# Zeros and scales of each kind of int4 unit in columns of their own, their transfer issued ahead of the wait for the packed weights' place

**Trace summary.** The page is one execution under the profiler, slowest core; times in us unless marked ns, Lnnn a source line. Parts: engine busy times, 40 slices in busy tenths (PEclk is TensorE's granted clock), DMA queues, the critical chain, the costliest instruction groups (busy, mean ns, idle before and its releaser), DMA issues.

```text
span 3329.9 us, 57577 instructions
## 1 busy us (share of the span) xinstructions
PE 2929.2 (88%) x21696; PEld 2176.2 (65%) x21696; DVE 2151.4 (65%) x2763; ACT 1337.3 (40%) x1533; POOL 134.2 (4%) x208
## 2 busy tenths in 40 slices
PE   2777887889999879988989998898998888999988
PEld 2544555556666568655878765687865587876677
DVE  6555455568888779879678769785987967030121
ACT  3323223247567335547316427533553732011120
POOL 1000000000000000000000000000000000000000
PEclk8888999989999989999999999999999999999999
DMA  7455655643343533242532342344324153232212
GB/s 249 159 191 194 231 219 203 234 174 143 138 184 104 234 146 129 93 180 81 219 150 111 128 178 94 123 194 174 125 90 187 69 214 147 96 128 103 103 70 86
DMA packets 72540, 505.70 MB, mean 152 GB/s; under 512 B 6752, under 2 KB 11360, under 8 KB 38048
## 3 DMA queue, kind: packets, MB, share of 16 engines
q1 hardware_dynamic: 49376, 384.34, 30.7%
q0 software_dynamic: 22976, 118.77, 9.1%
HBM read 384.32 MB, written 118.76 MB: 151 GB/s over the span
## 4 chain that ended last, share of the span: by engine, by line
PE 32%; issue 28%; DVE 22%; DMA 13%; ACT 3%; POOL 1%; SPq 0%; DVEq 0%; ACTq 0%; POOLq 0%
PE psum L1175 30%; DMA search_rows<-in_sd 6%; DMA search_rows<-s_dram 2%; DVE search_rows L918 2%; DVE rows L836 2%; DVE rows L837 2%; DMA rows<-in_qg 2%; PE psum L1166 2%; DVE transposed L766 1%; DVE junk L923 1%; DMA m_dram<-search_rows 1%; DVE weights L792 1%; DMA rows<-in_wg_a 1%; DVE candidates L896 1%; ACT transposed L527 1%
## 5 line engine op out<-in xcount | busy, mean ns | idle before, releaser
L1175 PE MATMUL psum<-weights,transposed 128*128 128x256 f16 (+3 forms) x20736 | 2783.7, 297 | 213.6 <-ACT y_rows L570 126.0
L1175 PEld LDWEIGHTS psum<-weights,transposed 128*128 128x128 f16 (+2 forms) x20736 | 2038.4, 99 | 951.9 <-issue 158.5
L561 ACT ACTIVATE junk<-search_rows,candidates 128x2752 uint8<-128x2752 f32 x252 | 650.3, 2581 | 118.8 <-DVE candidates L874 63.2
L883 DVE TENSOR_SCALAR_CACHE_REDUCE junk<-search_rows,candidates 128x2752 uint8<-128x2752 f32 x162 | 498.7, 3079 | 6.4 <-DVE candidates L896 0.6
L657 ACT ACTIVATE y_rows<-psum,h_unscales 128x256 f32<-128x256 f32 x128 | 60.5, 474 | 584.8 <-PE psum L1175 584.3
L883 DVE TENSOR_SCALAR_CACHE_REDUCE search_rows<-search_rows,candidates 128x2752 bf16<-128x2752 bf16 x90 | 277.1, 3079 | 3.9 <-DVE candidates L896 0.7
L766 DVE TENSOR_TENSOR transposed<-psum,transposed 128x1024 f16<-128x1024 f32 (+1 forms) x128 | 144.8, 1154 | 181.9 <-ACT transposed L527 181.5
L1166 PE MATMUL psum<-ident,rows 128*128 128x128 f32 (+1 forms) x832 | 128.4, 308 | 103.1 <-DVE transposed L766 87.5
L570 ACT ACTIVATE y_rows<-psum,unscales 128x344 f32<-128x344 f32 x256 | 130.3, 541 | 217.1 <-PE psum L1175 211.9
L576 ACT ACTIVATE rows<-rows,scales 128x2752 f16<-128x2752 f32 (+1 forms) x32 | 83.6, 2611 | 324.9 <-DVE rows L837 255.0
L1083 DVE SCALAR_TENSOR_TENSOR rows<-psum,unscales,rows 128x344 f32<-128x344 f32 x128 | 72.8, 573 | 202.3 <-PE psum L1175 202.3
(11 more groups left out here) (90 smaller groups left out, 1204.2 us busy)
## 6 DMA issues: line engine op xcount, KB each, us to landing
weights<-wd_dram SPq DMA_DIRECT2D x32, 2816.0 KB, 10.0
weights<-wgu_dram SPq DMA_DIRECT2D x32, 2752.0 KB, 9.8
search_rows<-s_dram SPq DMA_DIRECT2D x32, 1376.0 KB, 5.9
wd_dram<-rows POOLq DMA_DIRECT2D x16, 1408.0 KB, 5.2
s_dram<-y_rows POOLq DMA_DIRECT2D x32, 688.0 KB, 8.4
wgu_dram<-rows POOLq DMA_DIRECT2D x16, 1376.0 KB, 9.4
u_dram<-y_rows POOLq DMA_DIRECT2D x32, 688.0 KB, 3.9
rows<-u_dram SPq DMA_DIRECT2D x16, 1376.0 KB, 8.4
```

Source lines behind the costliest of these rows:

```text
L561: nc.scalar.activation(JUNK[:, 1, 0:I], a_row[0], ACT.Sign, scale=-1.0, bias=cand[:, 0:1].bitcast(FP32), accum_out=cnt[:, 0:1]).then_inc(a ...
L883: second = step.add(nc.vector.tensor_scalar(upper_junk if top else JUNK[:, 0, 0:I], upper if top else a_row[1], cand[:, 1:2].bitcast(FP32) ...
L1175: last = nc.tensor.matmul(PS[:, 4 + bank, 0:width], lhs(hx, kb, m), rhs(hw, kb, m), start=n == 0, stop=n == 3 * blocks - 1)
```

**Old kernel.**

- median of 3 runs: 3332.91 us (3328.71 to 3333.34)
- the profiled execution, its span: 3329.9 us
- TensorE busy: 2929.2 us (88%)
- VectorE busy: 2151.4 us (65%)
- ScalarE busy: 1337.3 us (40%)
- idle of VectorE ahead of L836: 122.4 us, 120.2 of them until the down units' scales landed
- mean granted TensorE clock: 0.954

**Reference program.**

```python
x = x + ln(attn(ln(x)));  x = x + ln(ffn(ln(x)))
# first layer
s = silu(x @ w_gate.T);  s[the k = I/2 smallest |s| of each row] = 0
y = (s * (x @ w_up.T)) @ w_down.T
# second layer: every weight comes from packed int4, two to an int32
hi = W_q >> 4 & 15;  lo = W_q & 15
w = (stack(hi, lo) - zero[:, :, None]) * scale[:, :, None]     # groups of 64
y = (silu(x @ Wg.T) * (x @ Wu.T)) @ Wd.T
```

**Modification.** For each kind of unit the zeros and scales get columns of their own in `search_rows` (beginning at 0, 344 and 688) and a semaphore of their own. SyncE issues their two transfers before it waits for the packed weights' place, and so ahead of the packed weights; before, they came behind that wait and behind the packed weights.

```diff
--- before.py
+++ after.py
@@ -179,7 +179,7 @@
         lo_done = sems("lo_done", 2)
         chunk_full = sem("chunk_full")
         split_hi, split_lo = sem("split_hi"), sem("split_lo")
-        unit_full, unit_zs = sem("unit_full"), sem("unit_zs")
+        unit_full, unit_zs = sem("unit_full"), [sem(f"unit_zs{k}") for k in range(3)]
         w_ready = sem("w_ready")
         u_hi, u_lo = sem("unit_hi"), sem("unit_lo")
         u_stored = sem("unit_stored")
@@ -284,15 +284,16 @@
 
             def unit(n, src, c, width, zeros_scales=None):
 
+                if zeros_scales:
+
+                    z, s, rep, cols, at, full = zeros_scales
+                    for k, a in ((0, z), (1, s)):
+                        sp.dma_start(a_row[k][:, at:at + cols], a[c].unsqueeze(1).to_broadcast([P // rep, rep, cols]))\
+                            .then_inc(full, 16)
                 sp.wait_ge(w_ready if zeros_scales else u_lo, n + 1)
                 alone(sp)
                 dst = raw(1, width).bitcast(INT32) if zeros_scales else raw(1, width)
                 sp.dma_start(dst, src[c]).then_inc(unit_full, 16)
-                if zeros_scales:
-                    z, s, rep, cols = zeros_scales
-                    for k, a in ((0, z), (1, s)):
-                        sp.dma_start(a_row[k][:, 0:cols], a[c].unsqueeze(1).to_broadcast([P // rep, rep, cols]))\
-                            .then_inc(unit_zs, 16)
 
             def for_magnitudes(i, ph, k):
                 src, n = (wu_a, KB * CW) if ph == 0 else (wd_a, IB * UW)
@@ -304,7 +305,7 @@
                 with sp.Fori(0, 4) as i:
                     chunk(i, ph)
                     for k, (q, z, s, rep, cols, _) in enumerate(UNITS):
-                        unit(i * 3 + (12 * ph + k), q, i + 4 * ph, q.shape[-1], (z, s, rep, cols))
+                        unit(i * 3 + (12 * ph + k), q, i + 4 * ph, q.shape[-1], (z, s, rep, cols, k * CW, unit_zs[k]))
                         if k != 2:
                             for_magnitudes(i, ph, k)
 
@@ -817,7 +818,7 @@
                 split_low(j, j, raw(j, KB * CW), AG)
             dve.wait_ge(split_lo, 4)
 
-            def dequantise(n, k, width, blocks):
+            def dequantise(n, k, width, blocks, loaded):
 
                 q = raw(1, blocks * width).bitcast(INT32).rearrange("p (j n) -> p j n", j=blocks)
                 w = raw(3, 2 * blocks * width)
@@ -826,12 +827,12 @@
                 dve.wait_ge(unit_full, n * 16 + 16)
                 nc.vector.tensor_scalar(wi[:, :, 0, :], q, 4, 15, ALU.logical_shift_right, ALU.bitwise_and)
                 then(nc.vector.tensor_scalar(wi[:, :, 1, :], q, 15, None, ALU.bitwise_and))
-                dve.wait_ge(unit_zs, n * 32 + 32)
+                dve.wait_ge(unit_zs[k], loaded)
                 if k < 2:
-                    z, s = (a_row[d][:, 0:width].unsqueeze(1).to_broadcast([P, 2 * blocks, width]) for d in range(2))
+                    z, s = (a_row[d][:, k * CW:k * CW + width].unsqueeze(1).to_broadcast([P, 2 * blocks, width]) for d in range(2))
                     w4, wi = (a.rearrange("p j e n -> p (j e) n") for a in (w4, wi))
                 else:
-                    z, s = (a_row[d][:, 0:blocks * width].rearrange("p (j n) -> p j n", j=blocks).unsqueeze(2)
+                    z, s = (a_row[d][:, k * CW:k * CW + blocks * width].rearrange("p (j n) -> p j n", j=blocks).unsqueeze(2)
                             .to_broadcast([P, blocks, 2, width]) for d in range(2))
                 then(nc.vector.tensor_tensor(w4, wi, z, ALU.subtract))
                 nc.vector.tensor_tensor(w4, w4, s, ALU.mult).then_inc(w_ready, 1)
@@ -851,7 +852,8 @@
                     for k, (_, _, _, _, _, mi) in enumerate(UNITS):
                         n = i * 3 + (12 * ph + k)
                         dve.wait_ge(u_lo, n + 1)
-                        w = dequantise(n, k, CW if k < 2 else UW, KB // 2 if k < 2 else JB)
+                        w = dequantise(n, k, CW if k < 2 else UW, KB // 2 if k < 2 else JB,
+                                       i * 32 + (128 * ph + 32))
                         unit_low(n, w, mi)
                     split_low(i + 4 * (ph + 1), i, raw(0, KB * CW), AG if ph == 0 else AU)
                     step.leave(kept, 4)
```

**Predicted.** VectorE's dequantisation and the transfers feeding it, not TensorE, were taken to bound the eight rounds. Down unit -1 to +1.5 us and gate unit +1.2 summed to about +1.3 a round, +10 us: 3343 us, 8 in 10 between 3300 and 3368.

**After the run.** The edit cost 1.2% of the run time.

The changed kernel took 3373.16 us (median of 4 runs, 3366.89 to 3376.28) against 3333.12 us before (3328.71 to 3333.67): a ratio of 1.0119, 95% interval 1.0104 to 1.0133, so 40 us slower. The prediction was 3343 us, with an upper end of 3368. Its direction was right and its size was not.

A forecast was written before the change was run, and what follows sets the result against it.

The forecast's parts named there:

- What the early issue was worth: Down unit's zeros and scales: issued some 8.6 us sooner, estimated to bring only 2 to 3 us.
- What was exposed: Down unit: packed weights wait behind zeros and scales, so both nibble operations stand exposed, +3.3 us a round.
- The gate unit: Gate unit: nothing comes earlier, packed weights follow 0.35 MB of zeros and scales, estimated +1.2 us a round.
- The sum: Eight rounds of three units: about +1.3 us a round, eight times +10 us; up unit stays hidden.
- The other side: Down unit: packed weights not held back, 14.97 us wait largely vanishes, up to 100 us less, near 3235; faster overall 0.32.

**Why the forecast of a small loss had the right sign and the wrong size.**

**The main cause.** Each round's down unit has 1.44 MB of zeros and scales, read as 4 rows of which each is sent to 32 partitions. The traces show such a transfer on about a quarter of the 16 transfer engines: 0.2 busy at about 105 GB/s, where full slices show 0.9 and about 430. In the trace before, the packets of such a stretch took 25.1% of the engines' time, four of 16, at 26 GB/s for each, where a full slice gives 27. The change put the packed weights behind it in SyncE's queue. They then landed 26.0 us after their issue instead of about 6, and the two nibble operations (3.2 us), which had been done under the wait for the scales, came behind the wait. That cost 3.4 us in each of eight rounds. With only the down unit's order changed the kernel took 26 us more than before; with the changed kernel's packed weights of the down unit moved to ScalarE's queue, they landed in 9.7 us and 25 of the 40 us came back.

**What the early issue was worth.** The forecast held that issuing zeros and scales 8.6 us sooner saves 2 to 3 us a round, although it had itself read that the few engines carrying them were busy from 358 to 390 us without a gap. This is the step that failed: the saving was nil. From the issue of the magnitudes' load, the transfer just ahead of them, to the landing of the last of the down unit's transfers it took 34.2 us before, 34.4 us after and 34.3 us with the packed weights on ScalarE's queue, in the mean of the eight rounds. The same work lies on those engines in each order, the magnitudes' load, the stores, zeros, scales and packed weights, and in these three the order only picked which landed last. With the zeros and scales from 16 rows instead of 4 the low stretch was gone, the down unit's subtraction came 15 us sooner in its round than in the changed kernel and the kernel took 3262.9 us (one run); so the quarter of the engines was the limit, and not the moment of the issue.

The forecast's figures didn't fit each other here: 3.3 us exposed less 2 to 3 us saved is +0.3 to +1.3 us a round for the down unit, where it wrote -1 to +1.5 and carried about +0.1 into its sum. With the saving at nil its own sum would have been 4.5 us a round, 36 us, near what was measured.

The Trainium skill (DMA: Bandwidth & Descriptors, Why a DMA increments its semaphore by 16 and not by 1) states that a transfer is split over the largest number of engines up to 16 that divides the slowest dimension of both sides. The traces agree: 4 rows ran at about a quarter of the full rate, 16 rows left no such stretch.

**What was exposed.** The 3.3 us for the two nibble operations were right: 1.62 and 1.61 us, and from the up unit's subtraction to the down unit's it took 35.4 us instead of 32.0.

The Trainium skill (DMA: Bandwidth & Descriptors, Queues, rings and completion order) states that an engine takes descriptors in the order of its ring, and that each issuing queue has rings of its own. The traces agree: the packed weights landed 26.0 us after their issue behind the scales in one queue, 9.7 us in a queue beside theirs.

**The gate unit.** Its packed weights now stand behind two more transfers and two more issues, with the chunk's wait still ahead of all of them. The forecast was 1.2 us a round, the traces show 0.8 (12.4 instead of 11.6 us from the chunk to the subtraction). With the down unit's order put back and only the gate and up units' zeros and scales ahead, the kernel took 13 us more than before (8 to 18). About 0.7 us a round at the gate unit is 6 of them and 0.4 us a round at the down unit 3; the rest is not tied to a cause.

**The sum.** Forecast 1.3 us a round and 10 us in all; measured 4.1 us a round and 33 us in the eight rounds, of 40 in all. The right sign was in part luck: 1.2 of the forecast's 1.3 us were the gate unit's, which measured 0.8, and the loss is mainly the down unit's, 3.4 us. The 7 us between lie near what separates executions: behind the last of these subtractions, where all the programs are alike, the profiled execution before took 2641 us, the one after 2651 us, and the others 2644 (down unit's order put back), 2645 (only the down unit ahead) and 2648 us (ScalarE's queue), all at a mean granted TensorE clock of 0.97. The 16-row kernel, the fastest, took 2651 us there too, so this difference doesn't go with the change's loss. Its cause stays open.

**The other side.** The forecast's strongest way to a gain, that the packed weights aren't held back and the wait vanishes, failed in both halves: they were held back, and where they weren't, on ScalarE's queue, the wait for the scales stayed at 11.3 us a round. With the source as 16 rows the wait vanished, and then the kernel was 73 us faster than before in its one run.

**A side effect that cost nothing.** With the down unit's zeros and scales ahead, the store of the gate unit's split weights lands later: ScalarE's wait for it grew from 8.74 to 12.66 us in the rounds compared, and the up unit's low part, the work of VectorE ahead of the down unit, ended 5 us later in its round. It still ended 15 us before the packed weights landed. In the 16-row kernel, where that slack is gone, this wait is on the path: the down unit's nibble operations start as soon as the up unit's low part is done.

**What to carry to other kernels.**

Before a transfer is issued earlier, look at the engines that carry it between its issue and its landing: where they never empty, as here, an earlier issue can save nothing and only change what lands last, so put last the transfer whose consumer has the least left to do. A long landing at a low rate and a low busy share meant few engines here; the wider transfer (16 source rows instead of 4) was then worth far more than any order tried (73 us gained, where each order cost 11 to 40 us). And what needs to overtake a slow transfer can go on another queue.

**What the runs showed of the hardware that was not expected.**

One thing was that a second issuing queue helps so much: 704 KB landed 26.0 us after the issue behind the slow transfers in SyncE's queue and 9.7 us after it on ScalarE's. The Trainium skill (DMA: Bandwidth & Descriptors, Issuing engines are not separate DMA queues) states that issuing from several engines saves only the time on the sequencer; here it also spared a wide transfer the wait behind a narrow one, and the measurement decides. Zeros and scales themselves landed no sooner for it.
